# Expert results kept in slot order, gathered into freed buffers, and summed behind the loop by three engines

### Which function is being tuned?

```python
logits = x @ gate_w.T                       # 64 experts
topk_w, topk_ids = top_k(softmax(logits), 6)
topk_w = topk_w / (sum(topk_w) + 1e-20)
gu = einsum('th,efh->tef', x, w_gate_up)    # 2 * 176 columns for each expert
act = silu(g) * u * comb                    # comb: topk_w at topk_ids, 0 elsewhere
routed = einsum('tef,ehf->th', act, w_down)
shared = (silu(sg) * su) @ ws_down.T        # 2 * 352 columns, every token
x = x + routed + shared
```

### What was edited?

Results are stored plainly, by ScalarE, in slot order (`y_sorted`), and read back with indirect gathers by (rank, token), one rank ("turn") after another, into the row buffers that the loop no longer needs (80 instead of 12 of them) and, for one rank, into the weight places. A gather of a rank and chunk waits until the last tile with a slot of it is stored. The shared experts' late chunks move from behind the loop to ahead of it. The stage `add_parts` is gone: behind the loop VectorE adds ranks to chunks 0 and 1, TensorE sums four ranks of chunks 2 and 3 in PSUM by products with the identity, and GpSimd adds one rank to every chunk (within the loop) and another to chunks 2 and 3. `route` sums all ranks' slots in one PSUM accumulation in place of the folds. `y_sorted` is filled with zeros in the dense layer. The loops of ScalarE and VectorE are unrolled. `placed`, `limit`, `slots` carry the waits and indices.

```diff
+            sp.wait_ge(zero_set, 1)
+            sp.dma_start(sorted_dram.rearrange("(n p) d -> p n d", p=P),
+                         zero[:, :].unsqueeze(1).to_broadcast([P, NTILE, D])).then_inc(zero_stored, 16)
+            sp.wait_ge(zero_stored, 16)
 
         @block.gpsimd
         def _(pool):
+            pool.memset(zero[:, :], 0.0).then_inc(zero_set, 1)
...
-FLIGHT = 12
+FLIGHT = 80
+GROUP = 8
+RESULTS = 8
+LANDING = 3
+ON_TENSOR = 2
+RANKS = (5, 4, 3, 2, 0, 1)
+IN_WEIGHTS = 4
 PLACES = 8
 BEHIND = 3
-PART_ROWS = TOP * T
-NOWHERE = 4 * PART_ROWS
...
-        x = [s.sbuf(f"x{z}", [P, ROW]) for z in range(L)]
+        work = s.sbuf("work", [P, 2 * (1 + nm) * CHUNK])
+        shared_gs = work[:, 0:2 * CHUNK].rearrange("p (z t) -> p z t", z=2)
+        shared_inner = work[:, 2 * CHUNK:].rearrange("p (z m t) -> p z m t", z=2, m=nm)
+        n_lent = work.shape[1] // ROW
+        n_own = L - NTT - n_lent
+        own = s.sbuf("own", [P, n_own, ROW])
+        lent = work[:, 0:n_lent * ROW].rearrange("p (n f) -> p n f", f=ROW)
+        homes = ((own, 0, n_own), (rows, n_own, NTT), (lent, n_own + NTT, n_lent))
+        x = [home[:, i, :] for home, _, n in homes for i in range(n)]
         picked = s.sbuf("picked", [P, NE])
...
+        def exists(n):
+            return 0 <= n < NTILE
+
+        def await_x(eng, n):
+
+            trip, z = divmod(n // GROUP, L // GROUP)
+            eng.wait_ge(x_loaded[z], 16 * (GROUP * trip + min(GROUP, NTILE - n // GROUP * GROUP)))
+
+        BY_VECTOR = NCH - ON_TENSOR
+
+        spare = wgu[:, 1:R, :, :].rearrange("p z k f -> p (z k f)")[:, 0:NTT * D].rearrange("p (i d) -> p i d", d=D)
+
+        def slot(turn, i):
+
+            return (turn if turn < IN_WEIGHTS else turn - 1) * NTT + i
+
+        def held(turn, c):
+
+            if turn == IN_WEIGHTS:
+                return spare[:, c * CT:(c + 1) * CT, :]
+            first = slot(turn, c * CT)
+            home, start = next((home, start) for home, start, n in homes if start <= first < start + n)
+            return home[:, first - start:first - start + CT, 0:D]
+
+        def await_held(eng, turn, c):
+
+            eng.wait_ge(gathered[c], 16 * CT * (turn + 1))
...
+            for c in range(NCH):
+                sp.wait_ge(finished, c + 1)
+                sp.dma_start(y_dram[c].rearrange("(i p) d -> p i d", p=P), x_sb[:, c * CT:(c + 1) * CT, :])\
+                    .then_inc(out_stored, 16)
+            sp.wait_ge(out_stored, 16 * NCH)
 
...
+            def shared_gate_up(c, m):
+                r, n = sizes[m], (c - EARLY) * nm + m
+                for first_col, out, freed, done in ((0, ps_g, shared_acted, shared_gate_done),
+                                                    (FS, ps_u, shared_gated, shared_up_done)):
+                    wait(pe, freed, n - 1)
+                    cols = slice(first_col + m * P, first_col + m * P + r)
+                    for k in range(KD):
+                        ins = pe.matmul(out[0:r, n % 2, :], shared.sgu[:, k, cols],
+                                        shared.xt[:, k, c * CHUNK:(c + 1) * CHUNK], start=k == 0, stop=k == KD - 1)
+                    ins.then_inc(done, 1)
+
+            def shared_down(c):
+                pe.wait_ge(shared_gated, (c - EARLY + 1) * nm)
+                wait(pe, late_added, c - EARLY)
+                for i in range(CT):
+                    for m, r in enumerate(sizes):
+                        ins = pe.matmul(ps_s[:, i, 0:D], shared_inner[0:r, c % 2, m, i * P:(i + 1) * P],
+                                        shared.sd[0:r, m, :], start=m == 0, stop=m == nm - 1)
+                ins.then_inc(shared_made, 1)
+
...
 
+            for c in range(EARLY, NCH):
+                shared_gate_up(c, 0)
+                if c > EARLY:
+                    shared_down(c - 1)
+                for m in range(1, nm):
+                    shared_gate_up(c, m)
+            for n in range(2):
+                look_up(n)
             pe.wait_ge(pads_set, 1)
-
-            def body(u):
-                gate_up(u.plus(1))
-                look_up(u.plus(3))
-                turn_h(u)
-                turn_x(u.plus(2))
-                down(u.plus(-1))
-
-            for n in range(2):
-                look_up(Tile(0, n))
+            shared_down(NCH - 1)
             for n in range(-2, NTILE + 1):
-                body(Tile(0, n))
+                gate_up(n + 1)
+                look_up(n + 3)
+                turn_h(n)
+                turn_x(n + 2)
+                down(n - 1)
+            for c in range(BY_VECTOR, NCH):
+                if c > BY_VECTOR:
+                    pe.wait_ge(y_copied, NTILE)
+                for turn in range(2, TOP):
+                    await_held(pe, turn, c)
+                    for i in range(CT):
+                        ins = pe.matmul(ps[:, (c - BY_VECTOR) * CT + i, 0:D], ident[:, :], held(turn, c)[:, i, :],
+                                        start=turn == 2, stop=turn == TOP - 1)
+                ins.then_inc(summed, 1)
 
...
+            def store(n):
+                if not exists(n):
+                    return
+                act.wait_ge(y_copied, n + 1)
+                act.dma_start(sorted_dram[n * P:(n + 1) * P, :], y[n % LY][:, :]).then_inc(y_stored[n % LY], 16)
+
+            def place(n):
+
+                if not exists(n):
+                    return
+                act.wait_ge(y_stored[n % LY], 16 * (n // LY + 1))
+                act.sem_inc(placed, 1)
+
+            for n in range(N_LATE):
+                shared_gate(n)
+            for n in range(-2, NTILE + 2 + LANDING):
+                copy_x(n + 2)
+                gate(n + 1)
+                store(n - 2)
+                place(n - 2 - LANDING)
 
...
+                    if m == 0 and c > EARLY:
+                        add_late(c - 1)
+            add_late(NCH - 1)
             dve.wait_ge(pads_set, 1)
-            loop(dve, body, lambda u: add_shared((u - LAST) // 2) if LAST <= u < NTILE and (u - LAST) % 2 == 0 else None)
+            for n in range(-2, NTILE + 1):
+                take_share(n + 2)
+                copy_h(n)
+                mul(n + 1)
+                copy_y(n - 1)
+                if n > 0 and n % CT == 0 and n // CT <= EARLY:
+                    add_early(n // CT - 1)
+            for turn in range(1, TOP):
+                for c in range(BY_VECTOR):
+                    await_held(dve, turn, c)
+                    if turn == 1:
+                        dve.wait_ge(pool_added, c + 1)
+                    else:
+                        dve.wait_ge(part_added, (turn - 2) * BY_VECTOR + c + 1)
+                    tiles = x_sb[:, c * CT:(c + 1) * CT, :]
+                    ins = dve.tensor_tensor(tiles, tiles, held(turn, c), ALU.add)
+                    ins.then_inc(part_added if turn < TOP - 1 else finished, 1)
+            for c in range(BY_VECTOR, NCH):
+                dve.wait_ge(summed, c - BY_VECTOR + 1)
+                dve.wait_ge(pool_added, NCH + c - BY_VECTOR + 1)
+                tiles = x_sb[:, c * CT:(c + 1) * CT, :]
+                dve.tensor_tensor(tiles, tiles, ps[:, (c - BY_VECTOR) * CT:(c - BY_VECTOR + 1) * CT, 0:D], ALU.add)\
+                    .then_inc(finished, 1)
 
...
             def fetch(n):
-                if n >= NTILE:
-                    return
                 z = n % L
+                if n == n_own + NTT:
+                    pool.wait_ge(shared_made, NCH - EARLY)
                 if n >= L:
                     pool.wait_ge(x_turned, n - L + 1)
-                    pool.wait_ge(shared_out, n - L + 1)
-                pool.indirect_dma_start(out=x[z][:, :], out_offset=None, in_=rows_dram[:, :],
-                                        in_offset=bass.IndirectOffsetOnAxis(ap=source[:, n:n + 1], axis=0))\
-                    .then_inc(x_loaded[z], 16)
-
-            def put(n):
-                pool.wait_ge(y_copied, n + 1)
-                pool.indirect_dma_start(out=parts_dram[:, :],
-                                        out_offset=bass.IndirectOffsetOnAxis(ap=target[:, n:n + 1], axis=0),
-                                        in_=y[n % L][:, :], in_offset=None, bounds_check=last_row,
-                                        oob_is_err=False)\
-                    .then_inc(y_placed[n % L], 16)
-
-            last_row = pool.to_reg(PART_ROWS - 1)
-            for n in range(L - 1):
+                    pool.wait_ge(share_taken, n - L + 1)
+                pool.indirect_dma_start(out=x[z], out_offset=None, in_=rows_dram[:, :],
+                                        in_offset=bass.IndirectOffsetOnAxis(ap=plan.source[:, n:n + 1], axis=0))\
+                    .then_inc(x_loaded[z // GROUP], 16)
+
+            def gather(turn, c):
+                k = RANKS[turn]
+                limit = plan.limit[0:1, c * TOP + k:c * TOP + k + 1]
+                pool.wait_ge(placed, pool.value_load(limit, min_val=1, max_val=NTILE))
+                pool.sem_inc(rank_placed, 1)
```

(144 more changed lines are left out.)

272 lines of the change are left out of this document (84 added, 188 removed).

### Where does the old version spend its time?

How to read it: one execution, slowest core, us unless ns; L and a number is a source line. 1 busy time by engine, 2 the same in 40 slices (tenths; PEclk the granted TensorE clock), 3 DMA queues, 4 the chain that set the end, 5 groups by cost and what they waited for, 6 DMA issues and landing times. The chain is left out here.

```text
span 1393.8 us, 21357 instructions
## 1 busy us (share of the span) xinstructions
PE 1253.9 (90%) x6241; PEld 882.5 (63%) x6241; DVE 772.9 (55%) x2026; ACT 451.0 (32%) x889; POOL 494.9 (36%) x594
## 2 busy tenths in 40 slices
PE   5879998988999999969799979669999999999975
PEld 3545555657888888846455546447777777777743
DVE  6658777846634343356445536735555555555556
ACT  2215554456523232222234422712222222222210
POOL 7003332343200000020300001857777777777720
PEclk9959999999999999989899989879999999999988
DMA  8798665601000000027543202076677666743248
GB/s 277 222 211 120 98 94 80 95 10 47 15 0 1 1 1 1 1 68 246 178 116 104 57 25 85 1 237 209 205 208 217 201 194 202 209 130 83 51 155 267
DMA packets 107295, 164.51 MB, mean 118 GB/s; under 512 B 24295, under 2 KB 56923, under 8 KB 107200
## 3 DMA queue, kind: packets, MB, share of 16 engines
q1 hardware_dynamic: 89824, 122.49, 33.5%
q0 software_dynamic: 15264, 38.69, 9.7%
q10 hardware_dynamic: 2112, 2.10, 0.4%
HBM read 122.43 MB, written 48.69 MB: 123 GB/s over the span
## 5 line engine op out<-in xcount | busy, mean ns | idle before, releaser
L1809 PE MATMUL experts_ps_gu<-experts_wgu,experts_xt 128*128 x636 | 227.3, 480 | 2.2 <-ACT experts_xt L1855 2.2
L941 DVE TENSOR_REDUCE att_mx<-att_ps 128x1 f32<-128x512 f32 (+3 forms) x240 | 151.8, 652 | 91.9 <-PE att_ps L739 53.3
L739 PE MATMUL att_ps<-stacks_ks,stacks_qs 96*128 96x512 f32 (+4 forms) x384 | 156.8, 476 | 31.0 <-PEq L165 16.4
L1938 POOL DMA_INDIRECT y_parts<-experts_y,moe_target x159 | 163.2, 1026 | 56.9 <-issue 35.7
L1932 POOL DMA_INDIRECT experts_x<-x_rows,moe_source x159 | 155.4, 978 | 58.3 <-issue 46.4
L1855 ACT ACTIVATE experts_xt<-experts_ps_x 128x256 f32<-128x256 f32 x159 | 61.1, 384 | 333.1 <-PE experts_ps_x L1798 327.2
L875 ACT ACTIVATE att_pt<-att_ps 128x1024 f32<-128x1024 f32 (+3 forms) x160 | 121.8, 764 | 135.1 <-PE att_ps L761 134.4
L1829 PE MATMUL experts_ps_y<-experts_wd,experts_ht 96*128 x636 | 163.7, 379 | 0.9 <-DVE experts_ht L1886 0.9
L1809 PEld LDWEIGHTS experts_ps_gu<-experts_wgu,experts_xt 128*128 128x128 f32 x636 | 108.7, 191 | 68.9 <-issue 35.7
L1886 DVE COPY experts_ht<-experts_ps_h 96x256 f32<-96x256 f32 x159 | 66.9, 421 | 120.8 <-PE experts_ps_h L1819 119.9
L739 PEld LDWEIGHTS att_ps<-stacks_ks,stacks_qs 96*128 96x128 f32 (+1 forms) x384 | 80.2, 214 | 83.0 <-issue 43.7
(11 more groups left out here) (224 smaller groups left out, 2234.2 us busy)
## 6 DMA issues: line engine op xcount, KB each, us to landing
experts_wgu<-L_ffn_w_gate_up SPq DMA_DIRECT2D x64, 352.0 KB, 3.5
stacks_qs<-q_parts SPq DMA_DIRECT2D x112, 128.0 KB, 3.4
stacks_ks<-k_parts SPq DMA_DIRECT2D x112, 128.0 KB, 4.2
experts_wd<-L_ffn_w_down SPq DMA_DIRECT2D x64, 192.0 KB, 4.3
combine_got<-y_parts SPq DMA_DIRECT2D x24, 512.0 KB, 8.9
v<-stacks_values SPq DMA_DIRECT2D x4, 1024.0 KB, 6.7
stacks_vs<-v SPq DMA_DIRECT2D x16, 256.0 KB
dense_words<-codes SPq DMA_DIRECT2D x3, 1024.0 KB, 10.0
```

Source lines behind the costliest of these rows:

```text
L739: ins = pe.matmul(out, qs[a][z][0:rows_a, h, i * P:(i + 1) * P], ks[a][z][0:rows_a, h, 0:width(i)], start=a == 0, stop=a == last_part and ...
L941: dve.tensor_reduce(mx[:, hs[0]:hs[-1] + 1, i], ps_1[:, (u.n * ng + g) % 2, 0:len(hs) * width(i)] .rearrange("p (h w) -> p h w", h=len(hs) ...
L1809: ins = pe.matmul(ps_gu[:, u.bank, 0:2 * FE], xt[:, u.bank, k, :], at_place(wgu, u, k), start=k == 0, stop=k == KD - 1)
L1938: pool.indirect_dma_start(out=parts_dram[:, :], out_offset=bass.IndirectOffsetOnAxis(ap=target[:, n:n + 1], axis=0), in_=y[n % L][:, :], i ...
```

### How fast was the old version?

| what | before |
|---|---|
| median of 3 runs (range) | 1395.46 us (1392.15 to 1397.12) |
| profiled execution: its time, its span | 1395.51 us, 1393.8 us |
| granted TensorE clock, mean | 0.949 of full speed |
| busy in the span: PE, DVE, ACT, POOL | 1253.9, 772.9, 451.0, 494.9 us |
| one tile in the steady loop (1273.58 to 1276.16, start of one L1829 group to the next) | 2.57 us |
| DMA traffic at 1000 to 1050, 1250 to 1300, 1300 to 1330 us | 205, 81, 35 GB/s |
| DMA traffic from 350 to 600 us (dense layer), mean | 2 GB/s |
| GpSimd product of two 128x1024 f32 tiles (L466) | 2426 ns |
| VectorE add of 128x1024 f32 (L2057) | 1222 ns |

### What was expected?

The prediction took TensorE to bound the expert loop. From 59.6 us behind the loop it took 22 us of later loop end and a 24 us tail: 13.6 us gained, 1380 span, 1382 us in time, between 1369 and 1403.

### Did it help?

Change in run time: -0.76%.

The changed kernel took 1382.05 us (median of 9 runs, 1379.97 to 1389.17) where the kernel before took 1392.15 us on the same chip (median of 9, 1390.18 to 1397.12): ratio 0.9924, 95% interval 0.9905 to 0.9944, some 10 us faster. The profiled execution took 1384.54 us, its span is 1382.8 us, its mean granted clock 0.958 (before 0.949).

What follows compares the result with a forecast made beforehand.

Steps and rivals of the forecast that it cites:

- the loop starting 22 us later: Ahead of the expert loop: first gate/up near 944 instead of 919, tiles fast at once, so the loop ends 22 us later.
- the loop itself unchanged: Expert loop: TensorE works through 159 tiles at 2.57 us each, and the change leaves that stretch alone.
- 24 us left behind it: Behind the expert loop: final gather, GpSimd and VectorE adds and a store take 24 us, in place of 59.6 us.
- the last gather: Behind the loop: goes out some 3 us after its end, lands 3 us later; the final adds and store follow.
- The gathers: GpSimd, 96 at about 1.3 us each; the last 32 begin 40 us before the loop's end and last about 42.
- 32 identity products: Behind the loop: TensorE sums two chunks in 14 to 17 us, the first chunk's last four held for the last rank.
- the shared experts' work: Ahead of the loop: late chunks' TensorE work, 37.6 us of products, put at 36 us from 907.5 with a wait.
- The slower case: Lowest ranks' last tile late, gathers start near tile 130, 60 us of them behind the loop: about 1420 us; slower 0.13.
- The smaller risk: Loop's start: 80 row fetches, weights and result stores near the DMA engines' limit; a late store holds ScalarE; no size given.

### Why was the prediction right in its number, and where its terms were wrong?

The prediction was 1382 us with the direction faster, and the kernel took 1382.05. That is partly luck: it summed three terms, the loop starting 22 us later, the loop itself unchanged, and 24 us left behind it. The second was wrong, the other two were too pessimistic, and the kernel before ran faster in the comparison than in the three runs that the prediction started from.

**Main cause: behind the expert loop the time from the last down product to the end of the span fell from 59.6 to 21.2 us, while the same work's new place and a slower loop gave back 30 of these 38 us.** Two runs divide the 38.4 us. With the shared experts moved ahead of the loop and nothing else changed, the tail was 53.9 us: 5.7 us come from that. With all of the change but every sum behind the loop left to VectorE it was 27.8 us: 26.1 us come from reading the results back, and adding the first rank on GpSimd, within the loop in place of a second stage. In the traces these are 11.0 us of stage change and first load that are gone (first add 11.5 us behind the last product in one run, 0.45 us in the other), the four adds that GpSimd does within the loop (4.6 us at 1.14), and adds that follow each other at 1.14 us instead of 1.63 because no load paces them (24 x 0.49 = 11.7 us), less 1.2 us for a later last store. The last 6.6 us come from dividing the sum behind the loop over VectorE, TensorE and GpSimd.

**The tail: near in size, another chain.** The prediction had 24 us and the trace 21.2. It let the last gather end the tail: issued 3 us behind the loop, landed 3 us later, then two GpSimd adds delayed by VectorE's, a VectorE add and a store of 3.4 us. The gathers were forecast well: the last 32 went out in 40 us, the last at 1358.97, 2.6 us ahead of the end of the last down product. But nothing behind the loop waited for it. GpSimd's two adds take a rank that had landed long before; they started at 1359.93 and delayed VectorE, not the reverse. What ends the tail is VectorE's row of 12 adds, 16.15 us without a gap (1362.02 to 1378.17), of which 2.45 us are that hold, and a store of 4.6 us. TensorE's 32 identity products, 14.0 us (1361.42 to 1375.40, forecast as 14 to 17), were through 0.5 us before VectorE had finished its ten adds of gathered ranks. Without the hold the last add would have waited for TensorE instead, so by an estimate from these times the hold cost about 1.6 us.

**The front.** The prediction put the shared experts' work at 36 us and the loop 22 us later; the work took 32.4 us (904.94 to 937.29), since it started on a TensorE that had been idle for only 0.67 us, and the loop came 18.5 us later. The 11.2 us in which TensorE stood idle ahead of the loop could not be filled whole. Moving the work alone cost 25.2 us ahead of the loop, with 4.86 us of the idle time left in front of it; in the changed kernel the move cost 18.5 us. The 6.7 us between the two go with the routing stage's folds, the VectorE instructions that merged the ranks' slots: the ranks are now summed in PSUM, the indices are ready 0.35 us after the last routing product instead of 4.6 us, the work starts so much sooner, and its first 16 products take 13.97 instead of 16.65 us. That the folds cause all 6.7 us was read from traces and not tried alone.

**The loop: the step that failed.** The prediction said that the change leaves the loop alone. From the third gate/up to the last down product it took 418.3 us instead of 406.8, 11.5 us more. Of these 9.5 us lie in 8 tiles. The diff puts four GpSimd adds of 2.3 us in an unbroken row into the loop, and VectorE's share product, which reads two tiles in SBUF, waited until the row ended: 8.99 us. TensorE then stood idle for 6.50 us and ran for 6 us at a granted clock of 0.50. The prediction knew the adds' length, and behind the loop it reckoned with GpSimd and VectorE delaying each other, but it gave the four adds within the loop no price. The trace of before had a warning: a scatter on GpSimd took 1.72 us where VectorE's 1.22 us add fell on it, and 0.98 us one tile earlier:

```profile
1326.52 1.22 DVE L1917 TENSOR_TENSOR all_x<-all_x,shared_out 128x1024 f32<-128x1024 f32 x1
...
1326.89 1.72 POOL L1938 DMA_INDIRECT y_parts<-experts_y,moe_target  x1 [1.59 <-DVE experts_y L1895]
```

Leaving the four adds out took the stretch from 418.3 to 407.2 us; spreading them out, with the whole sum computed, to 408.8. By the Trainium skill, page SBUF — State Buffer, section "Who interferes with whom", a VectorE instruction with two SBUF inputs contends with a GpSimd instruction that reads SBUF, and one with at most one SBUF input, outside VectorE's 2-port modes, does not; the traces agree with both halves (the share product went from 0.28 to 8.99 us; instructions with an operand in PSUM kept their 0.34 and 0.48 us beside an add).

The other part of the 11.5 us is 2.7 us in the loop's first 58 tiles, less 1.1 us at its end, where VectorE no longer adds the first two chunks' shared results.

**The rivals.** The slower case was that gathers start only near tile 130 because the lowest ranks come late. It did not happen: gathers began at 1172.68, near tile 91 ((1172.68 - 943.26) / 2.57 + 2). The smaller risk, crowded DMA engines at the loop's start, was real in load (share 0.94). TensorE had no idle time in that window, but the first 58 tiles took 151.6 us instead of 148.9. With the shared experts moved alone and the scatters kept, they took 149.3 us at a DMA share of 0.67; in the four traces with the gathered and stored results they took 150.3 to 151.6 at 0.91. So some 1 to 3 us go with the rest of the change; whether the DMA load, the unrolled loops of ScalarE and VectorE or something else causes them was not tried. The fill with zeros in the dense layer ran beside work that hardly uses the DMA engines; the dense layer's matmul groups have the same busy times in both traces.

**The sum.** Predicted from the kernel before: +22 - 35.6 = -13.6 us. Measured, from the first shared product of the routing stage on: +18.5 + 11.5 - 38.4, with rounding -8.3 us, and 10 us in the medians. So the gain came out a quarter smaller than forecast, and the lower median of the kernel before, 1392.15 us here and 1395.46 in the runs that the prediction started from, closed the distance.

### What carries over to other kernels?

Work that must be done after a loop can be read back and summed within it, if buffers come free before the loop ends; what stays behind is then the sum of the last parts, and dividing it over engines pays, less the time for which the engines hold each other up. Moving work into an idle gap pays at most the gap, and less when the work was covering something where it stood: here the loads of the second stage were hidden behind it (with the work gone, the adds waited 0.27 us and now and then 1.5 us for a load). Where an off-path engine gets elementwise work on SBUF, look at what VectorE does beside it with two SBUF operands, and give it that work in pieces no longer than the slack that VectorE's consumer has, not in one row.

### What did the runs show of the hardware?

- Four GpSimd adds in a row (9.24 us) held one VectorE instruction for 8.99 us: VectorE was not let in between two of them. Adds one at a time (2.37 us) made it 1.2 to 2.2 us long, at no cost to the loop that shows.
- Two GpSimd adds in a row behind the loop did the same to VectorE's adds: five took 8.21 us instead of 5.76.
- The other way round, a GpSimd gather that met VectorE's row of adds took 1.96 us instead of 0.95 (in the run with the adds spread out, at 1351.83 us):

```profile
1351.83 1.96 POOL L2076 DMA_INDIRECT experts_work<-y_sorted,moe_slots  x1 [0.30 <-issue]
```

- GpSimd sent out the first row fetches one each 1.25 us (0.95 busy and 0.30 between), at 282 GB/s and a DMA share of 0.94 together with weight loads and result stores, and TensorE had no idle time. The last 76 gathers (1264.73 to 1358.97) had the same spacing.
